# A remainder of the second layer's expert weights, moved from VectorE to GpSimd

## Chip, cores, metric

One Trainium2 chip, all 8 cores. Each core runs the same program on its own rows (two cores share one of the four batches and take half of its tokens each). The time is device microseconds of the slowest core; lower is better.

## What is computed

Two decoder layers over x of shape (4, 512, 256), each of three blocks, and each block is followed by a layer norm of x plus the block's result. The last block, the second layer's feed-forward, is the one that the change touches:

```python
    def _L1_ffn_ref(x, w_router, w1, w3, w2, sw1, sw3, sw2):
...
        probs = jax.nn.softmax(xf @ w_router, axis=-1)
        top_vals, top_idx = jax.lax.top_k(probs, TOP_K)
        gates = top_vals / jnp.sum(top_vals, axis=-1, keepdims=True)
        onehot = jax.nn.one_hot(top_idx, N_EXPERTS, dtype=xf.dtype)
        cw = jnp.einsum('tk,tke->te', gates, onehot)
        h1 = jnp.einsum('td,edh->eth', xf, w1)
        h3 = jnp.einsum('td,edh->eth', xf, w3)
        y = jnp.einsum('eth,ehd->etd', jax.nn.silu(h1) * h3, w2)
        out = jnp.einsum('etd,te->td', y, cw)
        out = out + jax.nn.silu(xf @ sw1) * (xf @ sw3) @ sw2
        return out.reshape(b, s, d)
```

There are 8 experts with a hidden size of 512 and one shared expert of the same size. All 9 are computed for every token.

## The kernel before

It is written by hand, engine by engine: one block of code for each of SyncE, TensorE, ScalarE, GpSimd and VectorE, each a straight list of instructions, and semaphores between them. Nothing reorders the lists, so the order of the code is the order on the engine.

The last stage computes the 9 experts in 36 chunks of 128 hidden units (`CH`, four chunks to an expert), for the core's 256 tokens. Products are made exact to nearly fp32 by splitting each operand into two fp32r parts, a head and a rest (what the rounding to fp32r took away), and by three matmuls for each product: head times head, rest times head, head times rest. For chunk c:

- SyncE loads the first weights (w1 and w3 columns, 128x512) and the second weights (w2 rows, 128x256) into `raw13` and `raw2`, which lie in `fbuf`, six slots each; a slot is loaded again when the rest of its old content has been made (`f_13l`, `f_2l`).
- ScalarE writes the heads, `w13h` (L943) and `w2h` (L949): a copy that rounds.
- GpSimd writes `w13l`, the rest of the first weights (L1080): raw minus head, both in SBUF.
- VectorE writes `w2l`, the rest of the second weights (L1569): the same subtraction on half as many columns.
- TensorE computes h1 and h3 into one bank (`first` below: 12 matmuls of 256 columns, L773 to L775 with `w13h`, `w13l`), and, three chunks later (`BEHIND`), the chunk's share of the output (`second`: 6 matmuls of 256 columns, the same lines with `w2h`, `w2l`).
- In between, ScalarE takes the tanh of h1 (L973), VectorE makes (tanh+1)*h1 (L1576) and multiplies by h3 (L1584, both shown as `r_c`, since the hidden values lie there; one operand is in PSUM), ScalarE writes the head of the hidden values `hmh` (L980), and VectorE their rest `hml` (L1563, both operands in SBUF).

TensorE's list is first(k), then second(k-3), for k from 0 to 38. It waits for the rest of the first weights ahead of first(k), for the product of chunk k-4 (a bank comes free), and, ahead of second(c), for both of VectorE's rests:

```python
                        pe.wait_ge(s["f_hl"], c + 1)
                        pe.wait_ge(s["f_2l"], c + 1)
```

ScalarE's list for round k is: tanh of chunk k, head of the hidden values of k-1, head of the first weights of k+3 (`AHEAD`), head of the second weights of k-1. VectorE's list for round k is: the (tanh+1)*h1 of k, the rest of the hidden values of k-1, the product of k, the rest of the second weights of k-1, then a step of the router's gates (small instructions, rounds 0 to about 10), and in every fourth round from round 7 on `evacuate`, which adds an expert's output into X (L1552, L1556). GpSimd's list is three rests of first weights ahead of the stage, the last steps of a layer norm, and then the other 33 rests of first weights with nothing between. Buffers: four slots for `w13h` and `w13l` (`N13`), three for `w2h` and `w2l` (`N2`), three for `hmh` and `hml` (`NM`).

Of the kernel before, what the change touches and what calls it, by code (L numbers as in the profile page):

```python
# [17 lines left out]
F32 = mybir.dt.float32  # L18
# [4 lines left out]
ALU = mybir.AluOpType  # L23
# [30 lines left out]
CH = HB1 * (NE + 1)  # L54
NR, N13, N2, NM = 6, 4, 3, 3
GATES_AT = 6
AHEAD, BEHIND = 3, 3
# [80 lines left out]
def decoder(nc, x, ctx_in, mask, weights, rows, cols, consts, b2rows, xt, f0, experts, out):  # L138
    with ExitStack() as ctx:
        def sb(name, shape, dt=F32):  # L140
            return ctx.enter_context(nc.sbuf_tensor(name, shape, dt))
# [18 lines left out]
        raw2 = fbuf[:].rearrange("p a b -> p (a b)")[:, NR * 512:NR * 768].rearrange("p (n b) -> p n b", b=D)  # L160
        w13h, w13l = sb("w13h", [P, N13, 512], F32R), sb("w13l", [P, N13, 512], F32R)
        w2h, w2l = sb("w2h", [P, N2, D], F32R), sb("w2l", [P, N2, D], F32R)
# [58 lines left out]
        s = {n: ctx.enter_context(nc.semaphore(n)) for n in SEMS}  # L221
# [53 lines left out]
        with nc.Block() as block:  # L275
# [714 lines left out]
            def _(pool):  # L990
# [59 lines left out]
                def rsqrt(st):  # L1050
                    pool.wait_ge(s[f"ln{st}_ag"], HN)
                    pool.tensor_scalar(veps[0][:], mv[0][:, :, 1], EPS, None, ALU.add).then_inc(s[f"ln{st}_ep"], 1)
                    pool.wait_ge(s[f"ln{st}_ep"], 1)
                    pool.tensor_tensor(rstd[0][:], veps[0][:], expo[:, 0:HN], ALU.pow).then_inc(s[f"ln{st}_rs"], 1)
# [23 lines left out]
                def rest_of_first(c):  # L1078
                    pool.wait_ge(s["f_13h"], c + 1)
                    pool.tensor_tensor(w13l[:, c % N13], raw13[:, c % NR], w13h[:, c % N13].bitcast(F32), ALU.subtract)\  # L1080
                        .then_inc(s["f_13l"], 1)

                for c in range(AHEAD):
                    rest_of_first(c)
                rsqrt(4)
                for c in range(AHEAD, CH):
                    rest_of_first(c)
                rsqrt(5)

            @block.vector  # L1090
            def _(v):
                V = nc.vector
# [426 lines left out]
                def gates():  # L1519
                    G = ga[0]  # L1520
                    v.wait_ge(s["q_lg"], 1)
                    V.tensor_copy(lg[0][:], bank[7][:, 0:HN * NE].rearrange("p (t e) -> p t e", e=NE)).then_inc(s["q_ls"], 1)
                    yield
                    v.wait_ge(s["q_ls"], 1)
                    yield from pick(0, own)
                    V.tensor_tensor(G[:, 0, :, 0:1], top[0][:, :, 1:2], top[0][:, :, 0:1], ALU.subtract).then_inc(s["q_a"], 1)
                    yield
                    v.wait_ge(s["q_e"], 1)
                    own.mark(V.tensor_scalar(G[:, 2, :, 0:1], G[:, 1, :, 0:1], 1.0, None, ALU.add))
                    own.wait()  # L1530
                    own.mark(V.reciprocal(G[:, 3, :, 0:1], G[:, 2, :, 0:1]))
                    own.wait()
                    yield
                    own.mark(V.tensor_tensor(G[:, 4, :, 0:1], G[:, 3, :, 0:1], G[:, 1, :, 0:1], ALU.mult))
                    own.mark(V.tensor_tensor(G[:, 5], oh[0][:, 0], G[:, 3, :, 0:1].to_broadcast([P, HN, NE]), ALU.mult))
                    own.wait()
                    own.mark(V.tensor_tensor(G[:, 6], oh[0][:, 1], G[:, 4, :, 0:1].to_broadcast([P, HN, NE]), ALU.mult))
                    own.wait()
                    yield
                    own.mark(V.tensor_tensor(G[:, 7], G[:, 5], G[:, 6], ALU.add))  # L1540
                    own.wait()

                    V.tensor_scalar(cmb[0][:], G[:, 7], 0.5, None, ALU.mult).then_inc(s["q_cmb"], 1)
                    v.wait_ge(s["q_cmb"], 1)

                def evacuate(e):
                    y = bank[6 + e % 2]
                    v.wait_ge(s["f_y"], HB1 * (e + 1))
                    if e >= 1:
                        v.wait_ge(s["f_ev"], e)  # L1550
                    if e == 0:
                        last = V.scalar_tensor_tensor(X[0][:], y[:, :].rearrange("p (t d) -> p t d", t=HN), 0.5,  # L1552
                                                      X[0][:], ALU.mult, ALU.add)
                    else:
                        for t in range(HN):
                            last = V.scalar_tensor_tensor(X[0][:, t, :], y[:, t * D:(t + 1) * D],  # L1556
                                                          cmb[0][:, t, e - 1:e], X[0][:, t, :], ALU.mult, ALU.add)
                    last.then_inc(s["f_ev"], 1)

                def rest_of_hidden(c):  # L1560

                    v.wait_ge(s["f_hh"], c + 1)
                    V.tensor_tensor(hml[:, c % NM, :], hmF[:, c % NM, :], hmh[:, c % NM, :].bitcast(F32), ALU.subtract)\  # L1563
                        .then_inc(s["f_hl"], 1)

                def rest_of_second(c):

                    v.wait_ge(s["f_2h"], c + 1)
                    V.tensor_tensor(w2l[:, c % N2], raw2[:, c % NR], w2h[:, c % N2].bitcast(F32), ALU.subtract)\  # L1569
                        .then_inc(s["f_2l"], 1)  # L1570

                gate = gates()
                for k in range(CH):
                    h13 = bank[2 + k % 4]
                    v.wait_ge(s["f_s"], k + 1)
                    own.mark(V.scalar_tensor_tensor(hsF[:, k % 2, :], hsF[:, k % 2, :], 1.0, h13[:, 0:HALF],  # L1576
                                                    ALU.add, ALU.mult))
                    if k >= 1:
                        rest_of_hidden(k - 1)
                    own.wait()  # L1580
                    if k >= NM:
                        v.wait_ge(s["f_hh"], k - NM + 1)
                        v.wait_ge(s["f_hl"], k - NM + 1)
                    V.tensor_tensor(hmF[:, k % NM, :], h13[:, HALF:S], hsF[:, k % 2, :], ALU.mult).then_inc(s["f_m"], 1)  # L1584
                    if k >= 1:
                        rest_of_second(k - 1)

                    next(gate, None)
                    if k >= HB1 + BEHIND and (k - BEHIND) % HB1 == 0:
                        evacuate((k - BEHIND) // HB1 - 1)  # L1590
                rest_of_hidden(CH - 1)
                rest_of_second(CH - 1)
                evacuate(NE)
                v.wait_ge(s["f_ev"], NE + 1)
                layernorm(5, "f_ln")
# [105 lines left out]
```

## Time and profile before

| | us |
|---|---|
| median of 3 runs | 357.28 |
| lowest, highest | 353.63, 357.5 |
| the profiled execution | 354.96 |
| its span, slowest core (core 0) | 353.4 |
| spans of the other cores | 344.2 to 352.5 |
| the stage of the change, core 0 | from 256.79 to the end |

Times in the rows are counted from the start of the span. Between the span and the time of the execution lie 1.56 us outside the profiled instructions. TensorE's matmuls overlap: one shows about 0.28 us, while the next starts 0.12 us after it, so the pace is read from start to start. VectorE and ScalarE overlap too: an instruction of 0.41 us is followed by the next after 0.33 us.

### The profile page before, as it was taken

To read this page: it belongs to the slowest core of one execution; us is meant where nothing else is said; L and a number is where in the kernel's file an instruction comes from. 1 tells how busy PE (TensorE), PEld (TensorE's weight loads), DVE (VectorE), ACT (ScalarE), POOL (GpSimd) and SP (SyncE) were. 2 spreads that over 40 slices of the span, in tenths; PEclk is the share of its full clock that TensorE was granted. 3 is DMA by queue.
4 is the path that set the end of the run, shared out by engine and by line. 5 is a ranking of instruction groups with operands and counts; after the bars stand their busy time and mean duration, and the time that the engine had idled before them with its cause. 6 is when DMAs were issued, how large, how long until landed. Compare 5 with 4: busy or idle time off the path is not lost.

```text
span 353.4 us, 6444 instructions; the slowest of 8 cores (344.2 to 353.4 us)
## 1 busy us (share of the span) xinstructions
PE 304.3 (86%) x1799; PEld 213.8 (60%) x1799; DVE 219.8 (62%) x536; ACT 129.5 (37%) x313; POOL 96.3 (27%) x112
## 2 busy tenths in 40 slices
PE   2799899999999598857989898986799889999981
PEld 1354423444436455846778577843399789999981
DVE  2446424555423779556677742443449999999993
ACT  1011133434252134406543210501146466666650
POOL 3433111112332210023220110051135455555521
PEclk9969858999999999988999989999989999999997
DMA  6998000000000000000000070004016446665200
GB/s 145 319 277 297 12 0 3 0 3 2 1 2 0 0 3 0 1 2 0 1 2 0 1 211 0 0 0 135 0 46 174 141 135 181 180 172 158 75 17 30
DMA packets 13970, 24.09 MB, mean 68 GB/s; under 512 B 2088, under 2 KB 8304, under 8 KB 13552
## 3 DMA queue, kind: packets, MB, share of 16 engines
q1 hardware_dynamic: 13936, 23.68, 22.8%
q8 instruction: 16, 0.26, 0.3%
q14 instruction: 18, 0.15, 0.2%
HBM read 23.41 MB, written 0.26 MB: 67 GB/s over the span
## 4 chain that ended last, share of the span: by engine, by line
PE 63%; DVE 16%; issue 11%; ACT 4%; DMA 2%; POOL 1%; DVEq 1%; SPq 0%; POOLq 0%; ACTq 0%
PE bank L462 6%; PE bank L773 6%; PE bank L334 6%; PE bank L416 6%; PE bank L774 5%; PE bank L775 5%; PE bank L471 3%; PE bank L615 3%; PE bank L339 3%; PE bank L395 3%; PE bank L424 2%; PE bank L707 2%; DMA W<-in_weights 2%; PE bank L431 2%; DVE stats L1097 2%
## 5 line engine op out<-in xcount | busy, mean ns | idle before, releaser
L1080 POOL TENSOR_TENSOR w13l<-fbuf,w13h 128x512 fp32r<-128x512 f32 x36 | 46.9, 1306 | 41.3 <-ACT w13h L943 40.0
L1201 DVE TENSOR_REDUCE nm<-bank 128x1 f32<-128x128 f32 (+3 forms) x64 | 28.4, 486 | 32.5 <-PE bank L424 32.4
L773 PE MATMUL bank<-XTh,w13h 128*128 128x256 f32 x144 | 41.5, 288 | 1.8 <-DVE XTl L1515 1.8
L774 PE MATMUL bank<-XTh,w13l 128*128 128x256 f32 x144 | 41.3, 287 | 0.0
L775 PE MATMUL bank<-XTl,w13h 128*128 128x256 f32 x144 | 41.2, 286 | 0.0
L416 PE MATMUL bank<-r_a 32*128 32x128 f32 (+3 forms) x128 | 37.7, 530 | 1.0 <-DVE nm L1201 0.5
L462 PE MATMUL bank<-r_a 32*128 32x512 f32 (+3 forms) x128 | 32.5, 528 | 0.7 <-ACT r_d L829 0.7
L1569 DVE TENSOR_TENSOR w2l<-fbuf,w2h 128x256 fp32r<-128x256 f32 x36 | 29.1, 807 | 1.1 <-ACT w2h L949 0.3
L773 PEld LDWEIGHTS bank<-XTh,w13h 128*128 128x128 f32 x144 | 28.1, 195 | 2.0 <-issue 2.0
L775 PEld LDWEIGHTS bank<-XTl,w13h 128*128 128x128 f32 x144 | 28.2, 196 | 0.0
L774 PEld LDWEIGHTS bank<-XTh,w13l 128*128 128x128 f32 x144 | 28.2, 196 | 0.0
L773 PE MATMUL bank<-w2h,hmh 128*128 128x256 f32 x72 | 22.0, 306 | 5.0 <-DVE w2l L1569 4.0
L980 ACT ACTIVATE hmh<-r_c 128x256 fp32r<-128x256 f32 x36 | 15.0, 417 | 24.3 <-DVE r_c L1584 23.9
L839 ACT ACTIVATE r_b<-bank 128x512 f32<-128x512 f32 (+1 forms) x32 | 14.7, 490 | 21.4 <-PE bank L462 21.0
L1563 DVE TENSOR_TENSOR hml<-r_c,hmh 128x256 fp32r<-128x256 f32 x36 | 22.3, 619 | 0.1
L943 ACT ACTIVATE w13h<-fbuf 128x512 fp32r<-128x512 f32 x36 | 22.0, 617 | 0.0
L615 PE MATMUL bank<-fbuf,r_b 128*128 128x256 f32 x72 | 19.0, 388 | 2.7 <-DVE r_b L1375 2.6
L774 PE MATMUL bank<-w2h,hml 128*128 128x256 f32 x72 | 20.3, 282 | 0.0
L775 PE MATMUL bank<-w2l,hmh 128*128 128x256 f32 x72 | 20.3, 282 | 0.0
L334 PE MATMUL bank<-XT,fbuf 128*128 128x256 f32 x72 | 19.4, 402 | 0.5 <-DVE lg L1314 0.5
L462 PEld LDWEIGHTS bank<-r_a 32*128 32x128 f32 x128 | 13.4, 198 | 10.2 <-issue 9.6
L416 PEld LDWEIGHTS bank<-r_a 32*128 32x128 f32 x128 | 16.2, 206 | 5.3 <-issue 4.7
(219 smaller groups left out, 608.2 us busy)
## 6 DMA issues: line engine op xcount, KB each, us to landing
fbuf<-in_experts SPq DMA_DIRECT2D x36, 256.0 KB, 3.1
fbuf<-in_experts SPq DMA_DIRECT2D x36, 128.0 KB, 2.8
fbuf<-in_f SPq DMA_DIRECT2D x1, 2304.0 KB
W<-in_weights SPq DMA_DIRECT2D x1, 1544.0 KB, 20.8
W<-in_weights SPq DMA_DIRECT2D x1, 1280.0 KB, 11.3
W<-in_weights SPq DMA_DIRECT2D x1, 776.0 KB, 13.2
BR<-in_rows SPq DMA_DIRECT2D x1, 516.0 KB, 18.6
XT<-in_xt SPq DMA_DIRECT2D x2, 256.0 KB, 5.9
```

What stands on the lines that cost most here:

```text
L334: last = mm(dst, wt[:, k, m0:m0 + P], rhs[:, k, :], start=(k == 0), stop=(k == KC - 1))
L416: mm(bank[n % RING][:, 0:P * (g + 1)], Q2[t][heads(i), g * P:(g + 1) * P], K2[t][heads(i), 0:P * (g + 1)], start=True, stop=True)
L462: mm(bank[4 + m % RING][:, 0:S - P * kb_], K2[t][heads(i), P * kb_:P * (kb_ + 1)], Q2[t][heads(i), P * kb_:S], start=True, stop=True).then ...
L615: last = mm(m_[2 + n % 2][:, t * D:(t + 1) * D], hx[h][:, n % 2, t * P:(t + 1) * P], fbuf[:, n, D:2 * D], start=True, stop=True)
L773: mm(dst, lh, rh, start=start, stop=False, skip_group_check=True)
L774: mm(dst, ll, rh, start=False, stop=False, skip_group_check=True)
L775: return mm(dst, lh, rl, start=False, stop=stop, skip_group_check=True)
L943: A(w13h[:, c % N13], raw13[:, c % NR], ACT.Copy).then_inc(s["f_13h"], 1)
L1080: pool.tensor_tensor(w13l[:, c % N13], raw13[:, c % NR], w13h[:, c % N13].bitcast(F32), ALU.subtract)\
L1201: V.tensor_reduce(nm[t % 2][:, at_:at_ + 1], bank[n % RING][:, 0:cols], AX.X, ALU.max)\
L1563: V.tensor_tensor(hml[:, c % NM, :], hmF[:, c % NM, :], hmh[:, c % NM, :].bitcast(F32), ALU.subtract)\
L1569: V.tensor_tensor(w2l[:, c % N2], raw2[:, c % NR], w2h[:, c % N2].bitcast(F32), ALU.subtract)\
```

## The change

The subtraction that makes `w2l` leaves VectorE's list and enters GpSimd's, with the same operands and the same two semaphores. On VectorE it stood after the product of each round. On GpSimd the rest of the second weights of chunk c now stands right behind the rest of the first weights of chunk c+4; the last four come alone at the end, ahead of the last layer norm's two instructions.

```diff
                 for c in range(AHEAD):
                     rest_of_first(c)
                 rsqrt(4)
-                for c in range(AHEAD, CH):
-                    rest_of_first(c)
+                for c in range(AHEAD, CH + AHEAD + 1):
+                    if c < CH:
+                        rest_of_first(c)
+                    if c > AHEAD:
+                        rest_of_second(c - AHEAD - 1)
                 rsqrt(5)
```

`rest_of_second` is moved as it is, with `V` become `pool`:

```diff
+                def rest_of_second(c):
+                    pool.wait_ge(s["f_2h"], c + 1)
+                    pool.tensor_tensor(w2l[:, c % N2], raw2[:, c % NR], w2h[:, c % N2].bitcast(F32), ALU.subtract)\
+                        .then_inc(s["f_2l"], 1)
...
                     V.tensor_tensor(hmF[:, k % NM, :], h13[:, HALF:S], hsF[:, k % 2, :], ALU.mult).then_inc(s["f_m"], 1)
-                    if k >= 1:
-                        rest_of_second(k - 1)
...
                 rest_of_hidden(CH - 1)
-                rest_of_second(CH - 1)
                 evacuate(NE)
```

On GpSimd, at the start of the stage, this is the piece of the difference (L1085 is the moved subtraction in the changed kernel):

```order
 L1052 TENSOR_SCALAR veps<-mv 128x2
 L1054 TENSOR_TENSOR rstd<-veps,K 128x2
-L1080 TENSOR_TENSOR w13l<-fbuf,w13h 128x512 x33
+L1080 TENSOR_TENSOR w13l<-fbuf,w13h 128x512 x2
+L1085 TENSOR_TENSOR w2l<-fbuf,w2h 128x256
+L1080 TENSOR_TENSOR w13l<-fbuf,w13h 128x512
+L1085 TENSOR_TENSOR w2l<-fbuf,w2h 128x256
+L1080 TENSOR_TENSOR w13l<-fbuf,w13h 128x512
+L1085 TENSOR_TENSOR w2l<-fbuf,w2h 128x256
```

A list of 33 equal instructions became one in which long and short ones alternate, and the first `w2l` stands behind the `w13l` of chunk 4.

On VectorE, in the last rounds, these rows stand in the kernel before (from round 35 to the end of the stage):

```order
L1576 SCALAR_TENSOR_TENSOR r_c<-r_c,bank 128x256
L1563 TENSOR_TENSOR hml<-r_c,hmh 128x256
L1584 TENSOR_TENSOR r_c<-bank,r_c 128x256
L1569 TENSOR_TENSOR w2l<-fbuf,w2h 128x256
L1556 SCALAR_TENSOR_TENSOR X<-bank,cmb,X 128x256 x2
L1563 TENSOR_TENSOR hml<-r_c,hmh 128x256
L1569 TENSOR_TENSOR w2l<-fbuf,w2h 128x256
L1556 SCALAR_TENSOR_TENSOR X<-bank,cmb,X 128x256 x2
```

And these in the changed kernel, where the lines have moved by two to eight:

```order
L1578 SCALAR_TENSOR_TENSOR r_c<-r_c,bank 128x256
L1571 TENSOR_TENSOR hml<-r_c,hmh 128x256
L1586 TENSOR_TENSOR r_c<-bank,r_c 128x256
L1564 SCALAR_TENSOR_TENSOR X<-bank,cmb,X 128x256 x2
L1571 TENSOR_TENSOR hml<-r_c,hmh 128x256
L1564 SCALAR_TENSOR_TENSOR X<-bank,cmb,X 128x256 x2
```

Every round of VectorE is one instruction shorter, and what stood behind `w2l` (the evacuation, the next round's first instruction) moves up.

## Rows read from the trace of the kernel before

**Rows 1.** The page: busy time of each engine in the span.

```profile
PE 304.3 (86%) x1799; PEld 213.8 (60%) x1799; DVE 219.8 (62%) x536; ACT 129.5 (37%) x313; POOL 96.3 (27%) x112
```

**Rows 2.** Busy time in stretches of the stage: length, engines, granted clock, DMA share, GB/s.

```profile
280.00:290.00 10.00, 8.48 (x66) 8.11 (x67) 9.37 (x23) 6.30 (x18) 4.85 (x4) 1.00 0.47 148
...
310.00:320.00 10.00, 9.84 (x81) 9.57 (x80) 9.85 (x21) 6.40 (x17) 5.91 (x5) 1.00 0.62 165
```

**Rows 3.** Waits in the stage: engine and line, releaser, us in total, times, longest.

```profile
ACT hmh L980 <- DVE r_c L1584: 23.9, 18, 2.4
...
PE bank L773 <- DVE w2l L1569: 4.0, 8, 0.9
```

**Rows 4.** TensorE's timeline: the first matmuls of second(0), second(15), second(30), second(34), second(35).

```profile
265.22 0.36 PE L773 MATMUL bank<-w2h,hmh 128*128 128x256 f32 x1 [0.30 <-DVE w2l L1569]
...
302.72 0.28 PE L773 MATMUL bank<-w2h,hmh 128*128 128x256 f32 x1
302.84 0.28 PE L774 MATMUL bank<-w2h,hml 128*128 128x256 f32 x1
...
337.19 0.36 PE L773 MATMUL bank<-w2h,hmh 128*128 128x256 f32 x1
...
344.09 0.36 PE L773 MATMUL bank<-w2h,hmh 128*128 128x256 f32 x1 [0.91 <-DVE w2l L1569]
...
345.55 0.36 PE L773 MATMUL bank<-w2h,hmh 128*128 128x256 f32 x1 [0.51 <-DVE w2l L1569]
```

**Rows 5.** Groups by line and shape, in the stage: count, busy us, mean ns, idle before.

```profile
L1080 POOL TENSOR_TENSOR w13l<-fbuf,w13h 128x512 fp32r<-128x512 f32 x33 | 43.2, 1310 | 41.3 <-ACT w13h L943 40.0
...
L1569 DVE TENSOR_TENSOR w2l<-fbuf,w2h 128x256 fp32r<-128x256 f32 x36 | 29.1, 807 | 1.1 <-ACT w2h L949 0.3
...
L1563 DVE TENSOR_TENSOR hml<-r_c,hmh 128x256 fp32r<-128x256 f32 x36 | 22.3, 619 | 0.1
...
L1584 DVE TENSOR_TENSOR r_c<-bank,r_c 128x256 f32<-128x256 f32 x36 | 14.9, 414 | 0.1
```

**Rows 6.** VectorE's timeline from 299 us: start, duration, line, tile.

```profile
299.04 1.32 DVE L1569 TENSOR_TENSOR w2l<-fbuf,w2h 128x256 fp32r<-128x256 f32 x1
300.28 0.86 DVE L1556 SCALAR_TENSOR_TENSOR X<-bank,cmb,X 128x256 f32<-128x256 f32 x2
...
301.39 0.41 DVE L1563 TENSOR_TENSOR hml<-r_c,hmh 128x256 fp32r<-128x256 f32 x1
301.73 0.41 DVE L1584 TENSOR_TENSOR r_c<-bank,r_c 128x256 f32<-128x256 f32 x1
302.06 0.41 DVE L1569 TENSOR_TENSOR w2l<-fbuf,w2h 128x256 fp32r<-128x256 f32 x1
```

**Rows 7.** GpSimd's timeline: three rests back to back ahead of the stage, one at its start, two in it.

```profile
235.98 3.72 POOL L1080 TENSOR_TENSOR w13l<-fbuf,w13h 128x512 fp32r<-128x512 f32 x3
...
263.49 1.29 POOL L1080 TENSOR_TENSOR w13l<-fbuf,w13h 128x512 fp32r<-128x512 f32 x1 [1.37 <-ACT w13h L943]
...
298.77 2.72 POOL L1080 TENSOR_TENSOR w13l<-fbuf,w13h 128x512 fp32r<-128x512 f32 x2 [1.85 <-ACT w13h L943]
```

**Rows 8.** GpSimd's groups by shape, whole span: the nearest kinds to the moved one.

```profile
L1007 POOL TENSOR_SCALAR_AFFINE_SELECT r_b<-r_b 128x256 f32<-128x256 f32 x16 | 6.7, 416 | 33.1 <-ACT r_b L839 33.1
...
L1015 POOL TENSOR_SCALAR veps<-mv 128x2 f32<-128x2 f32 x6 | 1.3, 222 | 56.7 <-DVE mv L1100 56.7
```

**Rows 9.** ScalarE's timeline: heads at the start of the stage, and the last ones.

```profile
262.73 0.62 ACT L943 ACTIVATE w13h<-fbuf 128x512 fp32r<-128x512 f32 x1
263.25 0.41 ACT L949 ACTIVATE w2h<-fbuf 128x256 fp32r<-128x256 f32 x1
...
342.48 0.41 ACT L949 ACTIVATE w2h<-fbuf 128x256 fp32r<-128x256 f32 x1
343.62 0.42 ACT L980 ACTIVATE hmh<-r_c 128x256 fp32r<-128x256 f32 x1 [0.73 <-DVE r_c L1584]
343.95 0.40 ACT L949 ACTIVATE w2h<-fbuf 128x256 fp32r<-128x256 f32 x1
```

More of the change, by code:

```diff
@@ L1564, in rest_of_hidden @@
                         .then_inc(s["f_hl"], 1)
[L1566 to L1570, printed above, removed]
                 gate = gates()
```

## The prediction

> **What bounds the kernel now.** I read the page first. TensorE is busy for 86% of the span and VectorE for 62%, GpSimd for 27% [rows 1], but a share over the whole span mixes stages, so the next view is the busy time by stretches. The change sits in the last stage, from 256.79 us on. There TensorE is busy for 9.84 of 10 us and VectorE for 9.85, at a granted clock of 1.00, which is the 2.4 GHz level [rows 2]. Two engines look full. The third view, the waits, says which one is late: TensorE waits in this stage for VectorE's w2l, 8 times, 4.0 us as that view counts it [rows 3].
>
> That count is too low, because a matmul's end is modelled. From start to start it is clearer. Neighbouring matmuls start 0.12 us apart (302.72 and 302.84) [rows 4], so one round of 18 costs 18 x 0.12 = 2.16 us. From the start of second(0) at 265.22 to that of second(30) at 337.19 [rows 4] lie 30 rounds: 71.97 us, 2.40 a round. TensorE needs 64.8 of them, so it lost 7.2 us, 0.24 a round. Then, at the end, second(34) and second(35) wait 0.91 and 0.51 us, again for w2l [rows 4].
>
> Why is VectorE late? Its instructions follow each other after 0.33 us (hml, product, w2l at 301.39, 301.73, 302.06) [rows 6]. A round has three that stay, (tanh+1)*h1, hml and product, 1.0 us in all, and a quarter of an evacuation (0.86 for its two instructions [rows 6], so 0.2). With w2l that makes 1.53 us, far under 2.40. The rest is waiting inside instructions. The w2l at 299.04 took 1.32 us [rows 6]; GpSimd's w13l had begun at 298.77, the pair of them lasts 2.72 us [rows 7], and the w2l ended about 0.3 us after the first of that pair. Over the stage w2l has a mean of 807 ns and hml of 619, while the product, which reads PSUM, has 414 [rows 5]. So VectorE loses (0.807-0.41) x 36 + (0.619-0.41) x 36 = 14.3 + 7.5 = 21.8 us, 0.6 a round, and only in the subtractions whose two operands both lie in SBUF.
>
> The Trainium skill, page "SBUF — State Buffer", section "Who interferes with whom", has a rule for it: a VectorE instruction with two SBUF inputs and a GpSimd instruction that reads SBUF need one shared port pair, and whichever starts first keeps it for the whole instruction. Rows 5 and 6 agree. The rule speaks against this change: w2l keeps needing that pair on GpSimd, and for longer.
>
> **The change part by part.** *VectorE* loses 36 subtractions: 36 x 0.33 = 11.9 us of pace and 14.3 us of waiting. Its round becomes 1.2 us plus whatever hml waits, well under 2.16 unless hml waits about 1 us each time. What was queued behind w2l, the gates, the evacuation and the next round, moves up.
>
> *GpSimd* gains 36 subtractions of 128x256. The trace has no such instruction. From below, an affine select of the same 256 columns with one input took 0.416 us; from above, w13l, twice as wide, took 1.31 [rows 5, 8]. A line through the smallest two-column instruction, 0.222 us [rows 8], and w13l gives 0.222 + (1.31-0.222) x 254/510 = 0.76 us. I take that, because w13l is the same operation on the same operands. Three w13l back to back take 3.72 us [rows 7], 1.24 a piece, against a duration of 1.31 in the stage: neighbours overlap a little. I take 1.27 and 0.72 as paces, together 1.99 us a round.
>
> The Trainium skill, page "GPSIMD Engine Reference", section 3.1, gives about 2.6 cycles an element at 1.2 GHz for two inputs, by which 256 columns cost 0.55 us before dispatch. With the 0.2 us of rows 8 for dispatch that estimate is 0.75, and the sum would not move.
>
> To that comes VectorE's hml, which takes turns with GpSimd as w2l did in rows 6. It costs GpSimd between nothing, where it falls into a gap, and the 0.3 us that the w2l of rows 6 took once GpSimd was done. In rows 7 the second w13l follows the first with a gap of about 0.1 (2.72 less 2 x 1.31), and is no longer for it. I take 0.2. GpSimd's round is then 1.99 + 0.2 = 2.19 us, with ends of 1.24 + 0.42 = 1.66 and 1.31 + 0.80 + 0.3 = 2.41 (0.80 if GpSimd's fixed part is 0.3). TensorE's is 2.16. So TensorE and GpSimd come out nearly level, and this is what the forecast hangs on.
>
> *Body.* The 7.2 us go, and (2.19-2.16) x 30 = 0.9 come back. With two rounds so nearly equal any irregularity lands on TensorE: four rounds of gates and eight evacuations. I leave 0.6 us for them. Net -5.7.
>
> *Start.* The first w2l now stands behind the w13l of chunk 4, which begins at 263.49 and lasts 1.29 [rows 7], although its own head is there at 263.25 + 0.41 = 263.66 [rows 9]. It ends at about 264.78 + 0.72 = 265.5, and second(0), which began at 265.22 [rows 4], starts 0.15 after that: +0.4. Behind it on GpSimd wait the next w13l; TensorE needs those more than two rounds later, and ScalarE makes their heads early, so nobody waits. SyncE's loads of second weights wait for GpSimd instead of VectorE, six slots ahead: nothing.
>
> *End.* second(34) needs the w2l whose head is done at 342.48 + 0.41 = 342.89 [rows 9]; with a start 0.1 later and 0.76 it is there at 343.75, and TensorE starts at 343.9 instead of 344.09. The last head is done at 343.95 + 0.40 = 344.35 [rows 9], so its w2l at 345.2 and TensorE at 345.35 instead of 345.55. The second gain stands on the first no further, since each hangs on its own head: -0.2.
>
> Sum: -5.7 + 0.4 - 0.2 = -5.5 us. From the profiled execution, 354.96, that makes 349.5. It lies 2.3 us under the median of the three runs, from which the sum would give 351.8. I say **350.5 us**, between the two.
>
> **The rivals.**
> 1. *GpSimd becomes the bound* (w13l, w2l and hml take turns, as w2l and w13l do in rows 6 and 7). At the upper end of the sum, 2.41 us a round, the body stays as it is now, 2.40; at 2.32 the 30 rounds give back (2.32-2.16) x 30 = 4.8 of the 7.2. For it speaks that no slack is left on GpSimd in either case; against it, that rows 7 show no w13l made longer by the VectorE instruction before it. Time: 354.96 - 7.2 + 4.8 + 0.6 + 0.2 = 353.4; from the median 355.7. No change to speak of.
> 2. *hml starves, and the kernel is slower.* Before, GpSimd idled 41.3 us between its w13l [rows 5], and VectorE got in there. If the next GpSimd instruction takes its turn ahead of the waiting hml, hml waits for a w13l and a w2l together, up to 2.0 us. VectorE's round is then 1.2 + 2.0 = 3.2, and behind hml stand the product, ScalarE's hmh (which waits 23.9 us for products already [rows 3]) and the heads. The point from which it decides is a mean wait of 1.2 us, where VectorE's round passes today's 2.40. With a mean of 1.4: 30 x (2.6-2.4) = +6, so 361. Against it: in that case GpSimd runs out of heads and leaves a gap, which hml gets. In rows 6 VectorE took over within 0.3 us of one w13l's end though another came.
> 3. *All is hidden.* GpSimd's round at 2.05, nothing left in the body: 354.96 - 7.2 + 0.4 - 0.2 = 348.0.
>
> The Trainium skill, page "Perfetto Trace Analysis", section "Optimizing Scalar/DVE Operations", warns that moving work between VectorE and GpSimd might not help because of the shared read port; rivals 1 and 2 are what that warning means here.
>
> **How the numbers follow.** Forecast 0.45, all hidden 0.17, GpSimd as the bound 0.31, starving 0.07. About 1% (3.5 us) is what a measurement of this kernel tells from no change. The forecast and rival 3 are faster by more; I move a little of the forecast, its own upper part, to no change. Faster 0.60, same 0.34, slower 0.06. The range goes from 346.5 (rival 3 and a low run) to 357.0 (rival 1 from the median, with part of its upper end at 2.41); the forecast and rival 3 alone lie in 347 to 353.
>
> **What would show it.** Right: TensorE's rounds from second(0) to second(30) at 2.16 to 2.22 us; VectorE's busy share in 310 to 320 us falls from 9.85 to about 7.5; hml keeps a mean over 0.5 us; w2l on GpSimd 0.70 to 0.80 us; GpSimd busy over 9 of 10 us. The step on GpSimd is wrong if w2l takes over 0.85 us or TensorE's waits name GpSimd's w2l or w13l in most rounds. The step on VectorE is wrong if TensorE waits for hml in most rounds. A second(0) before 265.2 us would refute the step on the start.

## The result, and the profile after

The changed kernel takes 350.21 us (median of 4 runs, 350.10 to 350.28), the kernel before 356.01 beside it (4 runs, 353.63 to 357.5): a ratio of 0.9847, 95% interval 0.9801 to 0.9893. So it is about 1.5% faster, clear of no change. In a later comparison the same pair gave 0.9889 (0.9847 to 0.9931). The forecast was 350.5 us. The profiled execution took 350.10 us; its slowest core is core 5. In some executions of these kernels the cores of one die run longer at a lower granted clock; the medians and ratios of the experiments below leave them out.

The page, busy time of each engine, answers to [rows 1]:

```profile
PE 301.7 (87%) x1799; PEld 214.2 (61%) x1799; DVE 199.8 (57%) x500; ACT 129.0 (37%) x313; POOL 124.6 (36%) x148
```

VectorE lost 20.0 us of busy time, GpSimd gained 28.3. The same two stretches as in [rows 2]:

```profile
280.00:290.00 10.00, 8.32 (x68) 7.97 (x67) 7.89 (x18) 6.04 (x17) 8.97 (x9) 1.00 0.49 142
...
310.00:320.00 10.00, 10.00 (x86) 10.00 (x85) 7.81 (x17) 6.78 (x19) 10.00 (x10) 1.00 0.64 178
```

TensorE has no gap left in 310 to 320 us; VectorE fell from 9.85 to 7.81 us, and GpSimd, 5.91 before, is full. The waits, answering to [rows 3]:

```profile
ACT r_c L973 <- PE bank L775: 20.7, 23, 2.8
...
PE bank L773 <- POOL w2l L1085: 3.8, 5, 1.0
ACT hmh L980 <- DVE r_c L1586: 3.7, 4, 1.6
```

ScalarE waited 23.9 us for VectorE's products and now 3.7; it waits for TensorE, as it should where TensorE is the bound. TensorE still waits for w2l, but for five of them only, and for GpSimd. These are the five in its timeline (second(0), 7, 8, 34 and 35), and between them second(9), at 287.21, and second(30), at 332.57, answering to [rows 4]:

```profile
265.58 0.36 PE L773 MATMUL bank<-w2h,hmh 128*128 128x256 f32 x1 [0.89 <-POOL w2l L1085]
...
281.60 0.36 PE L773 MATMUL bank<-w2h,hmh 128*128 128x256 f32 x1 [0.69 <-POOL w2l L1085]
...
284.98 0.36 PE L773 MATMUL bank<-w2h,hmh 128*128 128x256 f32 x1 [0.99 <-POOL w2l L1085]
...
287.21 0.28 PE L773 MATMUL bank<-w2h,hmh 128*128 128x256 f32 x1
...
332.45 0.28 PE L775 MATMUL bank<-XTl,w13h 128*128 128x256 f32 x1
332.57 0.28 PE L773 MATMUL bank<-w2h,hmh 128*128 128x256 f32 x1
...
339.22 0.35 PE L773 MATMUL bank<-w2h,hmh 128*128 128x256 f32 x1 [0.73 <-POOL w2l L1085]
...
340.67 0.36 PE L773 MATMUL bank<-w2h,hmh 128*128 128x256 f32 x1 [0.50 <-POOL w2l L1085]
```

From second(8) at 284.98 to second(30) at 332.57 lie 22 rounds of 2.163 us: TensorE runs at its own pace. The whole body, from second(0) at 265.58, takes 66.99 us, 5.0 less than before; of the 2.2 us above 64.8, 2.1 are the gaps at second(7) and second(8) (0.85 and 1.22 from start to start). In the kernel before, second(9) began here:

```profile
288.54 0.36 PE L773 MATMUL bank<-w2h,hmh 128*128 128x256 f32 x1
```

This splits the 7.2 us that TensorE lost there. The first nine rounds, in which VectorE also takes the gates' last steps and the first evacuation, took 288.54 - 265.22 = 23.32 us, 3.9 more than 9 x 2.16; the other 21 lost 3.3. The change took away all of the 3.3, and of the 3.9 it left 2.2 (287.21 - 265.58 = 21.63).

The groups of the stage, answering to [rows 5]:

```profile
L1080 POOL TENSOR_TENSOR w13l<-fbuf,w13h 128x512 fp32r<-128x512 f32 x33 | 45.5, 1379 | 10.9 <-ACT w13h L943 10.2
L1085 POOL TENSOR_TENSOR w2l<-fbuf,w2h 128x256 fp32r<-128x256 f32 x36 | 28.0, 780 | 3.3 <-ACT w2h L949 3.3
L1571 DVE TENSOR_TENSOR hml<-r_c,hmh 128x256 fp32r<-128x256 f32 x36 | 26.8, 744 | 0.3 <-ACT hmh L980 0.3
...
L1586 DVE TENSOR_TENSOR r_c<-bank,r_c 128x256 f32<-128x256 f32 x36 | 14.8, 412 | 0.1
```

The moved subtraction takes 0.78 us on GpSimd, hml waits more than before (744 ns, 619 before), and w13l has become longer (1379, 1310 before). A round of VectorE and of GpSimd, answering to [rows 6, 7]:

```profile
311.77 0.42 DVE L1578 SCALAR_TENSOR_TENSOR r_c<-r_c,bank 128x256 f32<-128x256 f32 x1 [0.61 <-ACT r_c L973]
312.11 0.87 DVE L1571 TENSOR_TENSOR hml<-r_c,hmh 128x256 fp32r<-128x256 f32 x1
312.90 0.41 DVE L1586 TENSOR_TENSOR r_c<-bank,r_c 128x256 f32<-128x256 f32 x1
```

```profile
310.51 1.48 POOL L1080 TENSOR_TENSOR w13l<-fbuf,w13h 128x512 fp32r<-128x512 f32 x1
311.94 0.75 POOL L1085 TENSOR_TENSOR w2l<-fbuf,w2h 128x256 fp32r<-128x256 f32 x1
312.65 1.49 POOL L1080 TENSOR_TENSOR w13l<-fbuf,w13h 128x512 fp32r<-128x512 f32 x1
```

VectorE's hml begins at 312.11, while GpSimd's w2l runs (311.94 to 312.69), and ends 0.29 us after it; the w13l that begins then takes 1.49 us instead of 1.31. So this round has one meeting, VectorE loses 0.45 us in it and GpSimd 0.18, and VectorE had still idled 0.61 us for the tanh ahead of it. Not every round costs GpSimd that much: its w13l takes from 1.30 to 1.49 us, 1.38 in the mean.

How the 4.9 us between the two profiled executions come about: both times the slowest core decides. TensorE's first matmuls of the stage, in the kernel before and in the changed one:

```profile
256.79 0.55 PE L773 MATMUL bank<-XTh,w13h 128*128 128x256 f32 x1 [1.76 <-DVE XTl L1515]
257.14 0.41 PE L774 MATMUL bank<-XTh,w13l 128*128 128x256 f32 x1
257.35 0.41 PE L775 MATMUL bank<-XTl,w13h 128*128 128x256 f32 x1
```

```profile
257.82 0.36 PE L773 MATMUL bank<-XTh,w13h 128*128 128x256 f32 x1 [1.76 <-DVE XTl L1523]
258.02 0.28 PE L774 MATMUL bank<-XTh,w13l 128*128 128x256 f32 x1
258.13 0.28 PE L775 MATMUL bank<-XTl,w13h 128*128 128x256 f32 x1
```

In the kernel before, that core's first chunk started its matmuls 0.21 us apart; in the changed one 0.12. The granted clock (third number from the end) says why; these are that stretch before and after:

```profile
256.70:260.50 3.80, 3.71 (x21) 3.74 (x22) 0.49 (x2) 0.72 (x2) 0.00 (x0) 0.62 0.02 4
```

```profile
257.70:260.20 2.50, 2.38 (x21) 2.41 (x21) 0.42 (x2) 0.61 (x2) 0.00 (x0) 1.00 0.02 7
```

It was 0.62 before, mostly the lower of the two levels (1.2 GHz), and 1.00 after (2.4 GHz). TensorE had waited 1.76 us just ahead of both, so what let the clock fall in one and not in the other stays open. Whether it falls differs from core to core and from run to run of one kernel, and a slow first chunk mostly costs 1.3 to 1.5 us (3.1 on core 5 of the kernel before): in the changed kernel the stage, from its first matmul to the end of its last, takes 83.8 us on the four cores that have 0.12 there and 85.3 on the four that have 0.21. Compared like with like, the stage went from 89.7 to 85.3 (0.21) and from 88.4 to 83.8 (0.12): -4.4 and -4.6 us. The rest is that the stage began 1.03 us later on the slowest core (257.82, 256.79 before) and without the slow first chunk (-1.5): 1.0 - 1.5 - 4.4 = -4.9.

### The profile page after: what moved, and what is told of

The parts are those of the page before. It is cut to its first block, busy times and chain, and to the rows that moved or that the text cites. A ratio compares the mean times of both kernels' runs of the same rounds, so it can differ in the third digit from the quotient of the medians.

```text
span 348.6 us, 6444 instructions; the slowest of 8 cores (338.7 to 348.6 us)
## 1 busy us (share of the span) xinstructions
PE 301.7 (87%) x1799; PEld 214.2 (61%) x1799; DVE 199.8 (57%) x500; ACT 129.0 (37%) x313; POOL 124.6 (36%) x148
## 4 chain that ended last, share of the span: by engine, by line
PE 64%; DVE 16%; issue 10%; ACT 4%; POOL 2%; DMA 2%; DVEq 1%; SPq 1%; ACTq 0%; POOLq 0%
PE bank L462 6%; PE bank L773 6%; PE bank L775 6%; PE bank L774 6%; PE bank L416 5%; PE bank L334 5%; PE bank L471 3%; PE bank L615 3%; PE bank L339 3%; PE bank L431 2%; PE bank L424 2%; PE bank L395 2%; PE bank L707 2%; DMA W<-in_weights 2%; DVE stats L1105 2%
## 5 line engine op out<-in xcount | busy, mean ns | idle before, releaser
L1080 POOL TENSOR_TENSOR w13l<-fbuf,w13h 128x512 fp32r<-128x512 f32 x36 | 49.2, 1370 | 10.9 <-ACT w13h L943 10.2
L416 PE MATMUL bank<-r_a 32*128 32x128 f32 (+3 forms) x128 | 36.4, 515 | 1.0 <-DVE nm L1209 0.5
L1085 POOL TENSOR_TENSOR w2l<-fbuf,w2h 128x256 fp32r<-128x256 f32 x36 | 28.0, 780 | 3.3 <-ACT w2h L949 3.3
L1571 DVE TENSOR_TENSOR hml<-r_c,hmh 128x256 fp32r<-128x256 f32 x36 | 26.8, 744 | 0.3 <-ACT hmh L980 0.3
L1578 DVE SCALAR_TENSOR_TENSOR r_c<-r_c,bank 128x256 f32<-128x256 f32 x36 | 15.0, 418 | 19.5 <-ACT r_c L973 19.1
L773 PE MATMUL bank<-w2h,hmh 128*128 128x256 f32 x72 | 20.7, 288 | 3.8 <-POOL w2l L1085 3.8
L973 ACT ACTIVATE r_c<-bank 128x256 f32<-128x256 f32 x36 | 13.8, 383 | 25.5 <-PE bank L775 20.7
L1015 POOL TENSOR_SCALAR veps<-mv 128x2 f32<-128x2 f32 x6 | 1.3, 219 | 61.1 <-DVE mv L1108 61.1
L615 PE MATMUL bank<-fbuf,r_b 128*128 128x256 f32 x72 | 19.7, 401 | 2.7 <-DVE r_b L1383 2.6
## 6 DMA issues: line engine op xcount, KB each, us to landing
W<-in_weights SPq DMA_DIRECT2D x1, 1544.0 KB, 21.8
```

The costliest lines, as they stand in the source:

```text
L416: mm(bank[n % RING][:, 0:P * (g + 1)], Q2[t][heads(i), g * P:(g + 1) * P], K2[t][heads(i), 0:P * (g + 1)], start=True, stop=True)
L615: last = mm(m_[2 + n % 2][:, t * D:(t + 1) * D], hx[h][:, n % 2, t * P:(t + 1) * P], fbuf[:, n, D:2 * D], start=True, stop=True)
L773: mm(dst, lh, rh, start=start, stop=False, skip_group_check=True)
L1085: pool.tensor_tensor(w2l[:, c % N2], raw2[:, c % NR], w2h[:, c % N2].bitcast(F32), ALU.subtract)\
```

## The experiments

The question was whether the cause is the one argued: w2l was late because VectorE's subtractions with both operands in SBUF wait for GpSimd's, and not because VectorE had too much to do; and what is left over. The stage is what tells the runs apart: the eight cores of a run agree in the body within 0.5 us, and mostly within 0.1, while whole times also hold what the earlier stages did. The table is worked out from the starts of TensorE's first matmuls of first(0), second(0) and second(30), and the end of the last one, on cores whose first chunk ran 0.12 us apart.

| | time, us | first(0) to second(0) | 30 rounds | a round | stage |
|---|---|---|---|---|---|
| before | 356.01 | 7.17 | 71.9 | 2.40 | 88.4 |
| changed | 350.21 | 7.76 | 67.0 | 2.23 | 83.8 |
| e1 | 347.77 | 6.71 | 64.8 | 2.16 | 80.7 |
| e2 | 357.12 | 8.04 | 73.9 | 2.46 | 91.6 |
| e3 | 348.03 | 6.71 | 65.7 | 2.19 | 81.5 |
| e4 | 353.59 | 7.17 | 70.6 | 2.35 | 87.1 |
| e5 | 347.63 | 7.55 | 65.3 | 2.18 | 81.9 |
| e6 | 351.31 | 7.13 | 65.1 | 2.17 | 81.5 |
| e7 | 346.42 | 6.72 | 64.8 | 2.16 | 80.0 |
| e8 (changed, again) | 350.26 | 7.76 | 67.0 | 2.23 | 83.8 |

e1, e2, e5 and e6 were run for their traces; their times are one execution each. The kernel before had a median of 354.3 us in the comparison of e1 to e4, and of 354.8 in that of e5 to e8.

**e1, the kernel before with a shorter w13l.**

```diff
-                    pool.tensor_tensor(w13l[:, c % N13], raw13[:, c % NR], w13h[:, c % N13].bitcast(F32), ALU.subtract)\
+                    pool.tensor_tensor(w13l[:, c % N13, 0:256], raw13[:, c % NR, 0:256], w13h[:, c % N13, 0:256].bitcast(F32), ALU.subtract)\
```

> The kernel before, but GpSimd makes the rest of the first weights for w1's 256 columns only, so each of its subtractions should take about 0.75 us instead of 1.31 (the rest of w3's columns is set to zero once, so h3 lacks that small term). VectorE's list is unchanged. Theory (w2l was late because VectorE's subtractions waited for GpSimd's to end): waits inside w2l and hml fall from 21.8 us to under 10, TensorE's rounds from second(0) to second(30) go from 2.40 to 2.16 to 2.25 us, the time falls by 3.5 to 5 us. Rival (VectorE simply had too much work, or ScalarE's heads came late): rounds stay at 2.35 to 2.40 us and the time within 1 us of before.

```profile
L1081 POOL TENSOR_TENSOR w13l<-fbuf,w13h 128x256 fp32r<-128x256 f32 x33 | 26.1, 790 | 52.1 <-ACT w13h L943 52.1
L1570 DVE TENSOR_TENSOR w2l<-fbuf,w2h 128x256 fp32r<-128x256 f32 x36 | 24.3, 676 | 0.8
...
L1564 DVE TENSOR_TENSOR hml<-r_c,hmh 128x256 fp32r<-128x256 f32 x36 | 15.1, 420 | 0.0
```

These are its groups. Nothing left VectorE, and the stage fell by 7.7 us, more than expected: w2l waits (676-410) x 36 = 9.6 us and hml hardly, 10 in all where it was 21.8, and rounds are at 2.16, those of the gates too. The rival is out. It is also a free measurement of the moved subtraction's size: 128x256 on GpSimd takes 0.79 us with VectorE about.

**e2, more work on GpSimd.**

```diff
                     pool.wait_ge(s["f_2h"], c + 1)
+                    pool.tensor_tensor(extra[:, c], raw2[:, c % NR, 0:64], w2h[:, c % N2, 0:64].bitcast(F32), ALU.subtract)
                     pool.tensor_tensor(w2l[:, c % N2], raw2[:, c % NR], w2h[:, c % N2].bitcast(F32), ALU.subtract)\
```

> The changed kernel, with one more subtraction of 64 columns on GpSimd ahead of each w2l, into a buffer that nobody reads; about 0.35 us each. Theory (GpSimd's round after the change is as long as TensorE's, 2.16 us, with no slack): TensorE's rounds go to 2.40 to 2.50 us, TensorE waits for GpSimd's w2l in most rounds, and the time rises by 7 to 10 us over the changed kernel. Rival (GpSimd only looks full because it follows ScalarE, and has 0.2 us or more to spare): rounds under 2.25 us, the time up by less than 3 us.

GpSimd's timeline in a round, on core 0:

```profile
301.23 1.29 POOL L1081 TENSOR_TENSOR w13l<-fbuf,w13h 128x512 fp32r<-128x512 f32 x1
302.49 0.32 POOL L1086 TENSOR_TENSOR extra<-fbuf,w2h 128x64 f32<-128x64 f32 x1
302.77 0.92 POOL L1087 TENSOR_TENSOR w2l<-fbuf,w2h 128x256 fp32r<-128x256 f32 x1
303.65 1.28 POOL L1081 TENSOR_TENSOR w13l<-fbuf,w13h 128x512 fp32r<-128x512 f32 x1
```

From w13l to w13l pass 2.42 us with no gap, TensorE's rounds are 2.46 in the mean, the stage rose by 7.8 us, and the time by 6.9, a little less than expected. (The wait view names GpSimd's w2l only five times on the slowest core, 4.2 us, not in most rounds; the rounds from start to start tell more.) Without the extra (0.28 from start to start) the 2.42 are 2.14, with one meeting in them (0.92 instead of 0.75): GpSimd's round and TensorE's 2.16 are level, as the sum had it. The changed kernel has next to no room on GpSimd.

**e3, a head start for GpSimd.** `AHEAD` is 4, and in each round ScalarE and GpSimd take the second weights first.

```diff
-AHEAD, BEHIND = 3, 3
+AHEAD, BEHIND = 4, 3
...
-                    if c < CH:
-                        rest_of_first(c)
                     if c > AHEAD:
                         rest_of_second(c - AHEAD - 1)
+                    if c < CH:
+                        rest_of_first(c)
```

> The changed kernel with four instead of three first weights made ahead of the stage, and with the second weights ahead of the first ones in each round of ScalarE and GpSimd. Theory (the longer wait ahead of second(0) is GpSimd's backlog: a long w13l stands ahead of the first w2l): the wait of 1.05 us ahead of second(0) falls under 0.2, the two waits in the gates' rounds (0.85 and 1.15) shrink by some tenths, the time falls by 1 to 1.5 us against the changed kernel. Rival (the head that ScalarE writes sets the start): the wait ahead of second(0) stays over 0.8 and the time within 0.5 us.

The wait at second(0) is gone, the two in the gates' rounds fell from 2.1 to 0.8 us, and the stage is 2.3 us shorter; the time, 348.03, is 2.2 us under 350.21, more than expected, though from another comparison, and against the kernel before it has a ratio of 0.9841 (0.9777 to 0.9905). The edit also brings ScalarE's head forward, so by itself it does not part the theory from the rival. The changed kernel's own trace does:

```profile
263.02 0.41 ACT L949 ACTIVATE w2h<-fbuf 128x256 fp32r<-128x256 f32 x1
```

The first head was done at 263.43, and GpSimd took up the w2l that needs it at 264.53, right behind a w13l (263.27 to 264.57). So the start was GpSimd's backlog.

**e4, odd chunks on GpSimd, even ones on VectorE.**

```diff
-                    if c > AHEAD:
+                    if c > AHEAD and (c - AHEAD - 1) % 2:
                         rest_of_second(c - AHEAD - 1)
...
+                    if k >= 1 and (k - 1) % 2 == 0:
+                        rest_of_second(k - 1)
```

(VectorE signals on a semaphore of its own, and TensorE and SyncE wait for the one that belongs to the chunk.)

> The second weights' rests of even chunks back on VectorE, those of odd chunks on GpSimd, which has then 1.6 us of its own work in a mean round. Theory (the waits ahead of second(0), second(7) and second(8) come from GpSimd's backlog): second(0) waits about 0.45 us as before the change, the two others under 0.5 together, rounds stay at 2.16, the time falls by 1 to 2.5 us against the changed kernel. Rival (those waits come from the gates' chain on VectorE and ScalarE, or VectorE's waits return with its share): the two waits stay over 1.5 us together, or rounds over 2.2 us, and the time is within 1 us of the changed kernel or above.

It came out as the rival's second part has it: a ratio of 1.0001 (0.9964 to 1.0039) to the kernel before, rounds at 2.35, nearly what they were. Only second(0) did as the theory said: it starts 7.17 us into the stage, as before the change.

```profile
L1576 DVE TENSOR_TENSOR w2l<-fbuf,w2h 128x256 fp32r<-128x256 f32 x18 | 20.1, 1114 | 0.8
```

The 18 that stayed on VectorE have a mean of 1114 ns: most of these (14 took about 1.2 us or more) meet a w13l. In the kernel before, 16 of 36 did, mostly those of even chunks, since VectorE and GpSimd had fallen into a pattern of two rounds. Half of VectorE's w2l work was gone, and little of its waiting, (1114-410) x 18 = 12.7 us where it was 14.3. That speaks for the theory's cause and against my use of it: I had reckoned with the work. It leaves the question of second(7) and second(8) open, since its own waits came in other places.

**e5, the changed kernel with the hidden values in PSUM.** The product is written to two banks that are free in this stage, so that hml reads one operand from PSUM. ScalarE's head of the hidden values reads them there too (0.38 us instead of 0.41).

```diff
+        hmP = [bank[n // 2][:, n % 2 * HALF:(n % 2 + 1) * HALF] for n in range(NM)]
...
-                    V.tensor_tensor(hmF[:, k % NM, :], h13[:, HALF:S], hsF[:, k % 2, :], ALU.mult).then_inc(s["f_m"], 1)
+                    V.tensor_tensor(hmP[k % NM], h13[:, HALF:S], hsF[:, k % 2, :], ALU.mult).then_inc(s["f_m"], 1)
```

> The changed kernel, with the hidden values (hmF) in PSUM, in two banks that are free by then, so that hml has one operand in PSUM and one in SBUF. Nothing moves in any list. Theory (two instructions wait for each other only where VectorE reads both operands from SBUF): hml's mean goes from 744 ns to 420 to 450, w13l's from 1370 to about 1300, w2l's from 780 to about 750; the wait ahead of second(0) shrinks from 1.05 to about 0.85 us and those ahead of second(7) and second(8) from 2.0 to about 1; the body from 67.0 to about 66 us. Rival (VectorE and GpSimd slow each other whatever they read, or the remaining waits come from the gates alone): hml stays over 600 ns, or the body within 0.2 us of 67.0.

```profile
L1081 POOL TENSOR_TENSOR w13l<-fbuf,w13h 128x512 fp32r<-128x512 f32 x33 | 42.8, 1296 | 12.4 <-ACT w13h L944 11.9
L1086 POOL TENSOR_TENSOR w2l<-fbuf,w2h 128x256 fp32r<-128x256 f32 x36 | 26.8, 746 | 3.6 <-ACT w2h L950 3.6
L1572 DVE TENSOR_TENSOR hml<-bank,hmh 128x256 fp32r<-128x256 f32 x36 | 15.0, 417 | 0.3 <-ACT hmh L981 0.3
```

All three durations fell to their undisturbed ones, as expected, and the gaps at second(7) and second(8) from 2.1 to 0.4 us, more than expected. So those needed hml and w13l in each other's way in the rounds of the gates. The Trainium skill, page "SBUF — State Buffer", section "Who interferes with whom", says that a VectorE instruction with at most one SBUF input, outside the two-port modes, does not contend with GpSimd; 417 ns agrees.

**e6, the same edit on the kernel before.** The edit of e5; w2l stays on VectorE.

> The kernel before, with hmF in PSUM; w2l stays on VectorE. Theory (what made w2l late was the sum of VectorE's waits behind GpSimd, and hml's share counts as w2l's does): hml's mean goes from 619 ns to 420 to 450, VectorE's round is 1.53 us plus at most 0.9, and TensorE's rounds fall from 2.40 to 2.16 to 2.25 us; the body from 72.0 to 65 to 67.5, with no work moved. Rival (w2l itself is what must leave VectorE, because each w2l that meets a w13l comes late by itself, as the run with odd and even chunks could also be read): rounds stay over 2.30 us.

```profile
L1570 DVE TENSOR_TENSOR w2l<-fbuf,w2h 128x256 fp32r<-128x256 f32 x36 | 31.8, 884 | 0.7 <-ACT w2h L950 0.3
L1564 DVE TENSOR_TENSOR hml<-bank,hmh 128x256 fp32r<-128x256 f32 x36 | 14.9, 413 | 0.0
```

The stretch from 310 to 320 us:

```profile
310.00:320.00 10.00, 10.00 (x86) 10.00 (x85) 9.94 (x20) 7.23 (x20) 6.06 (x5) 1.00 0.65 193
```

w2l waits as much as ever, (884-410) x 36 = 17 us, VectorE is busy for 9.94 of 10 us, and yet TensorE has no gap and rounds are at 2.17. By the prediction's sum VectorE's round is now 1.53 + 0.47 = 2.0 us, just under 2.16; it looks full all the same, since an instruction that waits shows as busy. So what made TensorE late was not w2l's waiting alone, but hml's and w2l's together. Without moving anything the stage is 2.3 us shorter than in the changed kernel. (Its 351.31 us are one execution, whose slowest core lost 3.8 us with slow first chunks; the kernel before stood at 354.8 beside it.) A rival reading of e4, that w2l itself had to leave VectorE, is out.

**e7, all of it.** e3 and e5 together, a fourth slot for the second weights (`N2`), and their heads and rests made a round earlier.

```diff
-NR, N13, N2, NM = 6, 4, 3, 3
-AHEAD, BEHIND = 3, 3
+NR, N13, N2, NM = 6, 4, 4, 3
+AHEAD, BEHIND = 4, 3
...
+                    if k < CH:
+                        split_second(k)
                     if k < CH - AHEAD:
                         split_first(k + AHEAD)
-                    if k >= 1:
-                        split_second(k - 1)
```

> The changed kernel with hmF in PSUM, four first weights made ahead, a fourth slot for the second weights (N2), and their heads and rests made one round earlier and ahead of the first weights' in each round. Theory: no wait ahead of second(0), under 0.5 us in the gates' rounds, rounds at 2.16, and at the end second(34) and second(35) wait only for hml, 0.4 to 0.6 us less in all; the stage falls from 83.8 us (first chunk at the full clock) to 80.5 to 81.2, the time by 2.5 to 3.3 us against the changed kernel on the same chip. Rival (GpSimd is still the bound, or the earlier heads of the second weights hold up ScalarE's tanh): stage over 82.5 us.

Rounds at 2.160 on all eight cores; at the end second(34) and second(35) wait for hml, 0.7 us in all where the changed kernel waits 1.2 for w2l; the stage takes 80.0 us, a little less than expected, and the time is 3.8 us under e8, more than expected. The ratio to the kernel before is 0.9764 (0.973 to 0.9799), that of the changed kernel beside it (e8) 0.9889 (0.9847 to 0.9931), so it beats both.

**e8, the changed kernel again**, in the same comparison as e5 to e7.

> The changed kernel once more, unedited, beside the other runs on the same chip: the stage at 83.8 us where the first chunk runs at the full clock and 85.3 where it does not, the time 1.2 to 1.9% under the kernel before. It serves as the measure for the run with all edits.

The 30 rounds came out the same to 0.1 us on all cores, and so did the stage where the first chunk runs at the full clock; on the three other cores it takes 85.0 to 85.2 us. The time is 1.1% under the kernel before (0.9889), where 1.2 to 1.9 were expected.

## Why the prediction was right, step by step

- *The cause.* VectorE's two subtractions, w2l and hml, waited for GpSimd, and so w2l came late: shown by e1, which shortens nothing but GpSimd's instruction, and by e4 (half of the work gone, the waiting and the rounds stayed) and e6 (hml's waiting gone, the rounds at 2.17) from two other sides. The prediction's sum for VectorE's round stops short, though: 1.53 + 0.6 = 2.13 us would fit into 2.16, and the rounds were 2.40, still 48.65 / 21 = 2.32 behind second(9). What fills the rest is not taken apart here. And that "only" subtractions with both operands in SBUF wait was too strong; the same trace has a gates' instruction of two columns with one tensor operand that took 1.25 us:

```profile
L1529 DVE TENSOR_SCALAR ga<-ga 128x2 f32<-128x2 f32 x1 | 1.2, 1248 | 0.0
```

- *GpSimd's round.* 0.76 us was taken for the moved subtraction; it took 0.78, and 0.746 where nothing meets it (e5). Paces of 1.27 and 0.72: 1.26 and 0.70 in e2. 0.2 for a meeting: 0.18 where there is one, about 0.11 a round in the mean (w13l 1.379 against 1.296 in e5, w2l 0.780 against 0.746). The sum of 2.19 is 2.14 by e2. The 0.9 us that were to come back in even rounds did not: these run at 2.16.
- *Irregular rounds.* 0.6 us was left for gates and evacuations, and this term was mis-sized: the first nine rounds lost 2.2 us, nearly all at second(7) and second(8). The prediction spread the 7.2 us evenly, 0.24 a round; the kernel before had lost 3.9 of them in these same nine rounds, and 2.2 of those outlived the move. The body as a whole was put at -5.7 and measured -5.0, a mean of 2.23 us a round, just outside the 2.16 to 2.22 that were named as the sign.
- *Start.* +0.4 forecast, +0.6 to +0.9 measured (first(0) to second(0): 7.17 to 7.76, and 8.43 to 9.29 with the slow first chunk). The first w2l took 0.91 us there instead of 0.76, hml having begun just ahead of it (264.23). The sign named for this step, a second(0) before 265.2, told nothing, since the stage itself began 1.03 us later:

```profile
263.27 1.30 POOL L1080 TENSOR_TENSOR w13l<-fbuf,w13h 128x512 fp32r<-128x512 f32 x1 [1.34 <-ACT w13h L943]
264.53 0.91 POOL L1085 TENSOR_TENSOR w2l<-fbuf,w2h 128x256 fp32r<-128x256 f32 x1
```

- *End.* -0.2 forecast; the two waits that the timeline shows went from 0.91 and 0.51 to 0.73 and 0.50, so -0.2, all of it at second(34).
- *The sum.* -5.5 forecast for the profiled execution, -4.4 to -4.6 measured in the stage like with like, -4.9 for the execution. The two errors, 0.7 in the body and 0.2 to 0.5 at the start, went the same way. The choice of 350.5, above the 349.5 of the sum, took that up by chance, and chance too that the stage's later begin (+1.0) and its fast first chunk (-1.5) largely cancelled.
- *The rivals.* GpSimd as the bound was close: 0.28 us more a round and the gain is gone and more (e2). Starving did not come: hml's mean of 744 ns is a wait of 0.33, far from the 1.2 at which it decides.

## What to carry to other kernels

Two engines that are both near 100% busy are not both the bound: look for instructions of one shape with two durations, here 0.41 and 1.3 us, and ask what runs beside the long ones. Where VectorE and GpSimd both read their operands from SBUF, moving an instruction from one to the other moves part of the waiting too: hml's went from 7.5 us to (0.744-0.41) x 36 = 12.0. Giving one operand of VectorE's instruction a place in PSUM took its waiting away, and was worth more in the stage (e6, 81.5 us) than the move (83.8). An engine's round counts with its waits in it, and only against the slowest engine's round: 17 us of waiting cost next to nothing in e6, and 22 us cost 7 in the kernel before.

## What the hardware showed beyond that

An instruction of two columns can wait nearly as long as one of 256. In the changed kernel this is VectorE's 1 + exp of the gates (L1537); its neighbour (L1539), as small, takes 0.17 us:

```profile
274.40 1.11 DVE L1537 TENSOR_SCALAR ga<-ga 128x2 f32<-128x2 f32 x1
275.62 0.17 DVE L1539 RECIPROCAL ga<-ga 128x2 f32<-128x2 f32 x1
275.96 0.42 DVE L1578 SCALAR_TENSOR_TENSOR r_c<-r_c,bank 128x256 f32<-128x256 f32 x1 [0.17 <-DVE ga L1539]
276.30 1.43 DVE L1571 TENSOR_TENSOR hml<-r_c,hmh 128x256 fp32r<-128x256 f32 x1
```

It took 1.11 us beside a w13l of GpSimd (274.19 to 275.49), has one tensor operand only, and put hml into the next w13l, 1.43 us. So small instructions of the gates take part in the gaps at second(7) and second(8). They did not make them alone: e5 took hml's waits away and not theirs, as these two of its groups show, and left 0.4 us of the 2.1.

```profile
L1543 DVE TENSOR_TENSOR ga<-ga 128x2 f32<-128x2 f32 x1 | 1.2, 1181 | 0.0
L1535 DVE TENSOR_TENSOR ga<-top 128x2 f32<-128x2 f32 x1 | 1.1, 1142 | 0.0
```

In the other direction an instruction of GpSimd that begins while VectorE's hml runs can be longer by some 0.18 us (1.31 to 1.49).
